# Attention path and feed-forward tail of a gated block: ends added in PSUM, path rows in token order, later unit sums moved to GpSimd

### What does this kernel compute?

```python
x = x + jnp.tanh(g_xattn[0]) * xattn(ctx_1024, layernorm(x))   # x1 below
x = x + jnp.tanh(g_ffn[0]) * ffn(layernorm(x), ...)

def align_one(small, large):          # 256 x 128 each, per batch
    D = pairwise_euclidean(small, large)
    R = dtw_cost(D)                   # r = d + min(up, left, diag)
    i_idx, j_idx, valid = backtrack(R, T_small, T_large)
    contrib = small[i_idx] * valid[:, None]
    return jnp.zeros((T_large, d)).at[j_idx].add(contrib)

def ffn(h, ...):                      # scores are 0 outside a token's own top k
    for e in range(8):
        g, u = h @ gate_w[e].T, h @ up_w[e].T
        out = out + scores[..., e:e + 1] * ((silu(g) * u) @ down_w[e].T)
```

### Which lines change?

- The sums of the two directions' ends are made by four small matmuls a lane in PSUM bank 5, and VectorE reads them there; the copy and two additions on VectorE go. The label of a place is held in the low bits of the place's number, so one shift of one element gives the entry. Lane 7's ends come after the last group of differences, not before it.
- For the last block, the masks of lanes 0 to 3 travel through DRAM in one load instead of four direct moves; lane 6's move is issued by ScalarE one group earlier, lane 7's alone at the end.
- ScalarE reverses columns for the second direction while it makes `upsum`, and makes a reversed copy `turned` of the signs (four instructions instead of one). VectorE then writes each path row directly as float32r in token order; the two ScalarE copies a row go.
- The matmuls that put `x` in PSUM stand before the map matmuls, not between the entry matmul and the path matmuls; five matmuls on zeros there become four, and the maps use four banks instead of six.
- At the end, unit 13 is summed by GpSimd, `down` of tile 40 comes a turn earlier, unit 14 is turned before the last `down`, and `x1` is added by VectorE in the last copy, not by TensorE.

```diff
--- before.py
+++ after.py
@@ -74,7 +74,8 @@
 PART_BANK = 7
 SUM_BANKS = [4, 5]
 SCALED_RING = 3
-MAP_BANKS = 6
+MAP_BANKS = 4
+LAST_ROWS = 4
 
 
 DOWN_LAG = 3
@@ -83,7 +84,7 @@
 WIDE_RING = 3
 UNITS = HALVES * EXPERTS
 V_SCORES, V_WIDE = 4, 9
-SCALE_FIRST = (0, UNITS - 3)
+SCALE_FIRST = (0, UNITS - 3, UNITS - 2)
 MIX = -1
 ORDER = [[0, 0, 1, 1, 2, 2, 3, 3, 4, 4, 5, 5, 6, 6, 7, MIX, 7, MIX, MIX, MIX, MIX],
          [0, 0, 1, 1, 2, 2, MIX, 3, 3, MIX, MIX, 4, 4, MIX, MIX, 5, 5, 6, 6, 7, 7]]
@@ -118,7 +119,7 @@
 def v_down(v):
 
     if v >= V_TOTAL - 4:
-        return V_TOTAL - 1 + max(0, v - (V_TOTAL - 3))
+        return V_TOTAL if v == V_TOTAL - 1 else V_TOTAL - 1
     h, e, m, w = tile_of(v)
     at = v + DOWN_LAG
     if v:
@@ -150,7 +151,7 @@
 
 def summed(u):
 
-    return 0 < u % EXPERTS and u < UNITS - 3
+    return 0 < u % EXPERTS and u < UNITS - 2
 
 
 def mix_pieces(m):
...
@@ -410,11 +411,11 @@
 
             return signs_stored[group % 4], 16 * (group // 4 + 1)
 
-        def mask_load(block):
+        def mask_load(block, lanes=LANES):
 
             src = bass.AP(sign_dram.tensor, (block * BLOCK + 1) * K_ROW,
-                          [[SLOT * K_ROWS * K_ROW, PROBLEMS], [(K_ROWS + LAG) * K_ROW, LANES], [1, BLOCK * K_ROW]])
-            return masks[block:P:BLOCKS].rearrange("g l r j m -> g l (r j m)"), src
+                          [[SLOT * K_ROWS * K_ROW, PROBLEMS], [(K_ROWS + LAG) * K_ROW, lanes], [1, BLOCK * K_ROW]])
+            return masks[block:P:BLOCKS, 0:lanes].rearrange("g l r j m -> g l (r j m)"), src
 
         def last_move(lane):
 
@@ -441,9 +442,9 @@
             return (group - FIRST_LOW,) if 0 <= group - FIRST_LOW < SWEEP_LOWS else ()
 
         meeting = slice(0, PROBLEMS)
-        place, place_label = xnT[meeting, 0, 0:2 * ROWS], xnT[meeting, 0, 2 * ROWS:4 * ROWS]
-        is_best, total = ctxsq[meeting, 0:2 * ROWS], ctxsq[meeting, 2 * ROWS:4 * ROWS]
-        ranked, ends = xnT[meeting, 1, 0:2 * ROWS], xnT[meeting, 1, 2 * ROWS:3 * ROWS]
+        WAYS = 2 * ROWS - 1
+        place, total = xnT[meeting, 0, 0:WAYS], bank[5][meeting, 0:WAYS]
+        is_best, ranked = ctxsq[meeting, 0:WAYS], xnT[meeting, 1, 0:WAYS]
 
         def last_row(lane):
 
@@ -464,7 +465,7 @@
                 if lane * LANE_COLS % P == 0:
                     sp.wait_ge(dist_stored[lane * LANE_COLS // P], 16 * DIRS)
                 sp.dma_start(*lanes_load(lane)).then_inc(lane_in[lane], 16)
-            sp.dma_start(xnT[meeting, 0, :], const_meet).then_inc(table_in, 16)
+            sp.dma_start(xnT[meeting, 0, 0:2 * ROWS], const_meet).then_inc(table_in, 16)
             for lane in range(LANES):
                 sp.wait_ge(lane_in[lane], 16)
             sp.dma_start(c16[:], const16).then_inc(c16_in, 16)
@@ -483,7 +484,9 @@
                     if last_group(block, LANES - 1) == group:
                         sp.wait_ge(*stored(group - 1))
                         sp.dma_start(*mask_load(block)).then_inc(masks_in, 16)
-                for lane in range(LANES - 2):
+                if last_group(BLOCKS - 1, LAST_ROWS - 1) == group:
+                    sp.dma_start(*mask_load(BLOCKS - 1, LAST_ROWS)).then_inc(last_in, 16)
+                for lane in range(LAST_ROWS, LANES - 2):
                     if last_group(BLOCKS - 1, lane) == group + 1:
                         sp.dma_start(*last_move(lane)).then_inc(last_in, 16)
             def score_row(h, e, rows):
...
@@ -529,15 +532,15 @@
             nc.gpsimd.memset(Dk[:, 1:LANE_COLS + 1, :], FAR).then_inc(cleared, 1)
             nc.gpsimd.memset(K[:, 0:2, :, :], 0.0).then_inc(cleared, 1)
 
-            pool.wait_ge(up_label_ready, 1)
+            pool.wait_ge(up_label_ready, 2)
             pool.wait_ge(c16_in, 16)
             pool.wait_ge(labels_ready, 1)
             nc.gpsimd.tensor_tensor(out=upsum[:], in0=upsum[:],
                                     in1=half16(c16, H_EXIT).unsqueeze(1).to_broadcast([P, BLOCK, ROWS]),
                                     op=ALU.add).then_inc(upsum_ready, 1)
             pool.wait_ge(upsum_ready, 1)
-            pool.wait_ge(copied, BLOCK + 1)
-            nc.gpsimd.tensor_tensor(out=exit2[:], in0=upsum[:], in1=signs[:, :, 0, :], op=ALU.mult).then_inc(exit_ready, 1)
+            pool.wait_ge(turned_in, 2)
+            nc.gpsimd.tensor_tensor(out=exit2[:], in0=upsum[:], in1=turned[:], op=ALU.mult).then_inc(exit_ready, 1)
             pool.wait_ge(xn2_ready, TILES)
             nc.gpsimd.memset(actor[32:ACTOR_PAD, :], 1.0).then_inc(actor_ones, 1)
 
...
@@ -643,6 +646,9 @@
                     context_low(group - CTX_LOWS - 1)
             for group in range(FIRST_TURN, GROUPS):
                 sign_group(group)
+                if last_group(BLOCKS - 1, LANES - 2) == group + 1:
+                    sc.wait_ge(signs_ready, 2 * (group + 1))
+                    sc.dma_start(*last_move(LANES - 2)).then_inc(last_in, 16)
                 if group - CTX_LOWS - 1 < BATCH:
                     context_low(group - CTX_LOWS - 1)
                 if group < FIRST_TURN + HIGHS:
@@ -650,8 +656,7 @@
                 for i in sweep_lows(group - 1):
                     move_low(i)
             sc.wait_ge(signs_ready, 2 * GROUPS)
-            for lane in range(LANES - 2, LANES):
-                sc.dma_start(*last_move(lane)).then_inc(last_in, 16)
+            sc.dma_start(*last_move(LANES - 1)).then_inc(last_in, 16)
             for i in range(SWEEP_LOWS, SWEEP_LOWS + GAP_LOWS):
                 move_low(i)
 
...
@@ -670,14 +675,14 @@
             copy_signs(0, slice(1, 2))
             sc.wait_ge(met, 1)
             sc.wait_ge(copied, BLOCK + 1)
-            nc.scalar.activation(upsum[:], signs[:, :, 1, :], ACT.Copy, scale=0.5 * LABEL).then_inc(up_label_ready, 1)
+            def by_token(dst, plane, scale, done):
+                nc.scalar.activation(dst[0:P // 2], signs[0:P // 2, :, plane, :], ACT.Copy, scale=scale).then_inc(done, 1)
+                nc.scalar.activation(dst[P // 2:P], signs[P // 2:P, :, plane, ::-1], ACT.Copy, scale=scale).then_inc(done, 1)
+
+            by_token(upsum, 1, 0.5 * LABEL, up_label_ready)
+            by_token(turned, 0, 1.0, turned_in)
             for i in range(SWEEP_LOWS + GAP_LOWS + BLOCK - 1, len(PIECES)):
                 move_low(i)
-
-            for r in range(BLOCK - 1, -1, -1):
-                sc.wait_ge(traced_ready, BLOCK - r)
-                nc.scalar.activation(path[0:P // 2, r, :], traced[0:P // 2, r, :], ACT.Copy).then_inc(path_ready, 1)
-                nc.scalar.activation(path[P // 2:P, r, :], traced[P // 2:P, r, ::-1], ACT.Copy).then_inc(path_ready, 1)
 
             def roots(h):
                 tiles = slice(h * BATCH, (h + 1) * BATCH)
@@ -724,9 +729,11 @@
                         if h:
                             sc.wait_ge(acc_ready, added(1, h - 1))
                         nc.scalar.activation(mix_sum[:], bank[7][:], ACT.Copy).then_inc(mix_ready, 1)
+                if v == V_TOTAL - 1:
+                    high_part(v - 1)
                 if v < V_TOTAL:
                     silu_tile(v)
-                if 1 <= v <= V_TOTAL:
+                if 1 <= v <= V_TOTAL and v != V_TOTAL - 1:
                     high_part(v - 1)
                 if v == 1:
                     sc.wait_ge(actor_ones, 1)
@@ -836,25 +843,17 @@
             link(nc.vector.memset(lab[:, :, 0:1], 0.0))
             dve.wait_ge(c16_in, 16)
             link(nc.vector.tensor_copy(lab[:, 0, 1:ROWS + 1], half16(c16, H_LABEL)))
-            dve.wait_ge(ends_psum, 2 * LANES)
+            dve.wait_ge(ends_psum, LANES)
             dve.wait_ge(table_in, 16)
-            link(nc.vector.tensor_copy(ends, bank[5][0:PROBLEMS, 0:ROWS]))
-            link(nc.vector.memset(total[:, 2 * ROWS - 1:2 * ROWS], FAR))
-            nc.vector.tensor_tensor(out=total[:, 0:ROWS], in0=ends, in1=bank[5][0:PROBLEMS, ROWS:2 * ROWS], op=ALU.add)\
-                .then_inc(dve_step, 1)
-            steps[0] += 1
-            link(nc.vector.tensor_tensor(out=total[:, ROWS:2 * ROWS - 1], in0=ends[:, 0:ROWS - 1],
-                                         in1=bank[5][0:PROBLEMS, ROWS + 1:2 * ROWS], op=ALU.add))
             link(nc.vector.tensor_reduce(out=cheapest[:], in_=total, axis=AX.X, op=ALU.min))
             link(nc.vector.tensor_scalar(is_best, total, cheapest[:, 0:1], None, ALU.is_equal))
             link(nc.vector.tensor_tensor_reduce(out=ranked, in0=is_best, in1=place, scale=1.0, scalar=0.0,
                                                 op0=ALU.mult, op1=ALU.max, accum_out=top_place[:]))
-            nc.vector.scalar_tensor_tensor(out=ranked, in0=place, scalar=top_place[:, 0:1],
-                                           in1=place_label, op0=ALU.is_equal, op1=ALU.mult,
-                                           accum_out=entry[:, BLOCKS - 1:BLOCKS]).then_inc(met, 1)
+            nc.vector.tensor_scalar(entry[:, BLOCKS - 1:BLOCKS].bitcast(U32), top_place[:].bitcast(U32), 15, None, ALU.logical_shift_left)\
```

(78 more changed lines are left out.)

### What did one profiled run look like?

The page is one execution under the profiler, slowest core; times in us unless marked ns, Lnnn a source line. Parts: engine busy times, 40 slices in busy tenths (PEclk is TensorE's granted clock), DMA queues, the critical chain, the costliest instruction groups (busy, mean ns, idle before and its releaser), DMA issues.

```text
span 245.3 us, 3366 instructions
## 1 busy us (share of the span) xinstructions
PE 200.9 (82%) x869; PEld 142.7 (58%) x869; DVE 199.8 (81%) x881; ACT 124.2 (51%) x227; POOL 33.9 (14%) x27
## 2 busy tenths in 40 slices
PE   7950476665678788935799999999998999999995
PEld 2640444453545456522357568787886778878884
DVE  3872788999999998897795778768899998999973
ACT  3250044657865644790066389655554664555640
POOL 8000000000000000006600010006442220222400
PEclk9995559988999999995589999999999999999999
DMA  6046669821111112000000000042474041411201
GB/s 220 0 127 123 96 239 372 300 80 39 60 55 42 58 42 70 16 0 1 3 0 0 0 0 3 7 128 70 165 203 123 13 116 47 128 43 43 79 9 43
DMA packets 13894, 19.38 MB, mean 79 GB/s; under 512 B 1828, under 2 KB 9508, under 8 KB 13620
## 3 DMA queue, kind: packets, MB, share of 16 engines
q1 hardware_dynamic: 13556, 18.51, 24.9%
q10 hardware_dynamic: 320, 0.67, 0.7%
HBM read 15.27 MB, written 3.83 MB: 78 GB/s over the span
## 4 chain that ended last, share of the span: by engine, by line
PE 48%; DVE 38%; DMA 4%; issue 4%; SPq 2%; ACT 2%; ACTq 0%; DVEq 0%; POOL 0%; POOLq 0%
DVE ring L828 10%; PE bank L1224 9%; PE bank L1226 9%; PE bank L1225 9%; DVE mring L823 7%; DVE mring L821 6%; PE bank L1095 5%; DMA Dk<-dist_dram 3%; DVE act_lo L1025 3%; DVE act L1011 2%; DVE lab L870 2%; DVE junk L882 2%; DVE DT L803 2%; SPq L466 2%; PE bank L1207 2%
## 5 line engine op out<-in xcount | busy, mean ns | idle before, releaser
L1133 PE MATMUL bank<-ring,c 128*128 128x256 f32 (+2 forms) x80 | 26.7, 418 | 30.8 <-DVE ring L828 30.8
L707 ACT ACTIVATE silu<-bank 128x512 f32<-128x512 f32 x42 | 25.0, 599 | 33.1 <-PE bank L1226 33.1
L828 DVE TENSOR_TENSOR_SCAN ring<-mring,Dk 128x33 f32<-128x33 f32 x142 | 32.2, 227 | 8.0 <-DMA Dk<-dist_dram 7.6
L1133 PEld LDWEIGHTS bank<-ring,c 128*128 128x128 f32 x80 | 14.5, 206 | 40.7 <-DVE ring L828 27.1
L603 ACT ACTIVATE K<-bank,c 128x256 f16<-128x256 f32 (+2 forms) x40 | 17.6, 510 | 40.6 <-PE bank L1134 40.6
L1011 DVE TENSOR_TENSOR act<-silu,bank 128x512 f32<-128x512 f32 x42 | 28.7, 685 | 10.2 <-ACT silu L707 7.9
L1025 DVE TENSOR_TENSOR act_lo<-act,act_hi 128x512 fp32r<-128x512 f32 x42 | 34.8, 829 | 0.3 <-ACT act_hi L713 0.3
L1224 PE MATMUL bank<-xT_hi,gu_hi 128*128 128x512 f32 x82 | 33.2, 405 | 0.8 <-DVE act L1016 0.8
L1226 PE MATMUL bank<-xT_hi,gu_lo 128*128 128x512 f32 x82 | 32.6, 398 | 0.0
L1225 PE MATMUL bank<-xT_lo,gu_hi 128*128 128x512 f32 x82 | 32.3, 394 | 0.0
L821 DVE TENSOR_TENSOR mring<-ring 128x32 f32<-128x32 f32 x142 | 27.4, 193 | 5.9
(11 more groups left out here) (185 smaller groups left out, 351.5 us busy)
## 6 DMA issues: line engine op xcount, KB each, us to landing
score_wide<-score_dram SPq DMA_DIRECT2D x16, 256.0 KB, 3.2
gu_w<-w_gu SPq DMA_DIRECT2D x1, 2688.0 KB, 11.4
sign_dram<-K SPq DMA_DIRECT2D x16, 128.0 KB, 1.7
dn_w<-w_down SPq DMA_DIRECT2D x1, 1344.0 KB, 14.9
score_mix<-score_dram SPq DMA_DIRECT2D x8, 160.0 KB, 3.2
dist_dram<-DT SPq DMA_DIRECT2D x4, 256.0 KB, 2.4
Dk<-dist_dram SPq DMA_DIRECT2D x8, 128.0 KB
masks<-sign_dram SPq DMA_DIRECT2D x15, 64.0 KB
```

The source lines that it names most:

```text
L707: nc.scalar.activation(silu[:, v % 2, :], bank[v % 2][:], ACT.Silu).then_inc(silu_ready, 1)
L828: nc.vector.tensor_tensor_scan(out=ring[:, u, :], data0=mring[:, u, :], data1=Dk[:, :, t], initial=FAR, op0=ALU.min, op1=ALU.add)\
L1133: mm(dst, ident, left, start=True, stop=False)
```

### How fast was the old version?

| | |
|---|---|
| time, three runs | 247.27 us (246.37 to 247.51) |
| time of the profiled execution | 247.21 us |
| its span | 245.3 us |
| mean granted TensorE clock | 0.93 of full |
| TensorE (PE) busy | 200.9 us (82%) |
| VectorE (DVE) busy | 199.8 us (81%) |
| ScalarE (ACT) busy | 124.2 us (51%) |
| GpSimd (POOL) busy | 33.9 us (14%) |
| chain that ended last | PE 48%, DVE 38%, DMA 4% |

### What did the forecast say?

The prediction took TensorE to bound both places where the change can shorten the end, the path stage and the tail; 1.85 + 1.3 + 0.3 = 3.4 us off gave 243.9 us, range 242.6 to 246.2.

### Did it help?

Faster: a run takes 0.56% less time than it did.

| | before | changed |
|---|---|---|
| median of 20 runs | 247.64 us (246.37 to 248.16) | 246.06 us (244.86 to 249.91) |
| profiled execution | 247.21 us, span 245.3 us | 245.30 us, span 243.5 us |
| PE / DVE / ACT / POOL busy | 200.9 / 199.8 / 124.2 / 33.9 us | 203.0 / 198.4 / 123.7 / 35.6 us |
| mean granted clock | 0.93 | 0.922 |

The ratio is 0.9944, 95% interval 0.9924 to 0.9963: about 1.4 us faster, where 3.4 us were forecast.

The account below looks back on a forecast made before the run.

Parts of the forecast that it names:

- path 1.85 us: Path stage: x matmuls move ahead and ScalarE's copies go, so the last path matmuls follow VectorE, ending at 132.2, not 134.05.
- tail 1.3: Tail: TensorE loses x1 matmuls (0.86 us) and turns, but VectorE's last low part and scaling set the pace: 1.3 us off.
- labels 0.3: Sweep's end: one ScalarE move less helps, added sync-queue load ahead of lane 5's move takes most back: 0.3 us gained.
- which the forecast held untouched: Stages between the changed places, the look-ups among them, were to stay untouched and shift as a whole.
- if TensorE reaches its full clock soon enough: Path stage: condition for the 1.85 us, keeping up with a row every 1.06 us; four matmuls need 0.93 us at full clock.
- a rival that would make the kernel slower: Path stage: TensorE stays at half clock, 1.86 us a row, rows end near 138.8; about 250.4 us; chance of slower 0.05.
- unit 14's turns: Tail: unit 14's turns, 0.9 us of the 1.35 us, were to leave the stretch behind the last down matmuls.
- the last masks alone release the labels: Sweep's end: VectorE's search becomes shorter, but the last masks, not the search, release the labels; 0.3 us gained there.
- ScalarE's longer upsum and turned signs: ScalarE's work at twice the old 1.91 us for each plane ends near 116, in time for GpSimd's second multiply.

### Why the forecast had the direction right and the size wrong

The change was forecast at 243.9 us, 3.4 us faster, within 242.6 to 246.2 us and at least 0.5% faster with a chance of 0.86. Over 20 runs the median was 246.06 us against 247.64 us and the ratio 0.9944 (0.9924 to 0.9963). The direction held, though the interval does not exclude a gain of less than 0.5%; the size came out at 1.4 us, less than half. The median lies in the range only near its upper end, and none of the three terms (path 1.85 us, tail 1.3, labels 0.3) came out as priced.

**Main cause of the gain.** The path part: VectorE writes each path row in token order itself, and TensorE no longer has the x matmuls between the entry matmul and the first row. With this part alone undone the kernel took 247.96 us, 0.9996 of the kernel before, against 245.79 us and 0.9934 for the changed kernel measured beside it. The tail gives 0.55 us and the labels take 0.5 us back, so these two cancel. By the traces, the direct rows are the half of the path part that counts at full clock: with the two ScalarE copies a row, ScalarE hands the last row over 0.92 us behind VectorE, and the stage takes 11.56 us instead of 10.81.

**Path, forecast 1.85 us.** The forecast took the stage from the entry matmul to the last path matmul from its measured 12.47 us to 10.6 us, where the last row's four matmuls follow VectorE. This step failed because it compared two stages at different clocks. The 12.47 us contain x matmuls at 1.2 GHz (3.35 us), and the 10.6 us suppose 2.4 GHz at the first row. Each order has both states. The new one took 10.67 to 10.86 us in five traces whose first row met the full clock, and 11.50 us in the trace where the clock had just fallen. The old one took 12.47 us at half clock and 11.56 us where the clock was full (its x matmuls then take 1.91 us). At full clock that is 0.75 us (11.56 to 10.81), and 0.97 us between the first two traces (12.47 to 11.50), each with a stretch at half clock. Another 0.30 us comes from the look-ups, which the forecast held untouched: TensorE does the x matmuls at 107.5 to 109.5, the clock is then still full at the first maps, and the first look-up starts 0.48 us behind the labels instead of 0.78. Where the clock had fallen before the maps in spite of the x matmuls (two traces), the look-ups gained 0.1 us only. So about 1.0 to 1.3 us, not 1.85.

**The condition "if TensorE reaches its full clock soon enough".** It was named, and put as a rival that would make the kernel slower. The mechanism is real: without the twelve matmuls on zeros around the entry matmul TensorE idled, the stage took 12.47 us, and the kernel took 247.07 us, 0.9987 of the kernel before, so nearly the whole gain was gone. Its size in the forecast (the path's end at 138.8 instead of 134.05, all eight rows at half clock and 1.86 us each) was too large: a row took 1.71 us at half clock, and the clock came back while TensorE was busy with the path; in the profiled execution it was full again from about 127 on, with six of eight rows' matmuls still to do. The Trainium skill, TensorE: Matmul & The Clock Gate, section "What's actually happening", says the gate's window runs free of the kernel, so that the point of transition varies from run to run; the two traces of the changed kernel, 11.50 and 10.81 us, agree.

**Tail, forecast 1.3 us, measured 0.55 us.** With the old tail put back the stretch from the last gate and up matmul to the last result took 6.99 us again, against 6.44 us. The forecast let TensorE lose x1's matmuls and eight of sixteen turns (transposing matmuls) ahead of the last down product, and unit 14's turns behind it. The step that failed took unit 14's turns off the stretch behind the last down without putting them on the one ahead of it: sixteen turns stand there in both kernels. Ahead, from the last gate and up matmul to the end of the last down, 4.75 us became 4.32: x1's matmuls (0.86 us) and unit 13's turns (0.9 us) go, unit 14's (0.9 us) come, and TensorE waits about 0.3 us for GpSimd's added sum, which takes 1.58 us; the last 0.1 us is not accounted for. Behind, 2.24 us became 2.12 only: unit 14's turns used to fill the time in which VectorE scales unit 15, and now TensorE waits 0.5 us there.

**Labels, forecast 0.3 us earlier, measured 0.5 us later.** The step that failed was that the last masks alone release the labels. Those did come earlier: the first step on them starts 4.82 us after the sweep's end instead of 5.41. But the next step, the scan, needs ScalarE's copy of signs, and ScalarE first makes three moves of low weight parts that wait for TensorE. The change gives TensorE four end matmuls a lane instead of two, with lane 7's behind the last differences, just ahead of those low parts; they start 2.18 us after the sweep instead of 1.73, and the scan comes 6.68 us after it instead of 6.19. Two runs show it: with the old ends and search the labels took 16.42 us instead of 17.04, and with one move less ahead of the copy 15.95 us, which brought the kernel to 244.60 us, 0.9893 of the kernel before. A queue that was hidden behind the masks became the wait.

**What held.** ScalarE's longer upsum and turned signs ended at 116.06, and GpSimd's second multiply started at 116.47 in both kernels. Head and body of the feed-forward are equal to 0.01 us in the two profiled executions.

**What stays open.** What the x move adds to the direct rows: with the x matmuls put back alone the time was 245.66 us and the ratio 0.994, no different from the changed kernel, while its one trace had the slowest path stage of all (12.91 us, at half clock through its x matmuls). At full clock that order would take 10.85 us by an estimate from its matmuls (0.39 + 1.91 + 1.08 + 32 of 0.233 us), no more than the changed kernel's 10.81. The x move alone is thus not shown to gain anything, and no run undoes the direct rows alone. How often each kernel meets which clock is not known either.

### What carries over to other kernels?

When work moves off TensorE's path, price both sides at the same granted clock, for another engine can be what holds the stage at the other clock, and look at which clock the next matmuls will meet once the engine has less to do; one trace shows one of the states. When a transfer that releases a stage is sped up, follow every input of the stage's first instructions, for a queue that was hidden behind the transfer is the next wait. Turns taken from behind a dependent step and put ahead of it are a gain only if something else fills the wait they filled.

### What did the runs show of the hardware that was not expected?

The clock can also fall while TensorE is never idle. In the run with the old ends and search, windows of 4 us near the start of the feed-forward's body read:

```profile
144.00:148.00 4.00, 4.00 (x22) 2.63 (x22) 2.99 (x7) 3.95 (x5) 0.00 (x0) 1.00 0.00 0
148.00:152.00 4.00, 4.00 (x20) 3.42 (x20) 3.06 (x11) 3.15 (x6) 0.00 (x0) 0.72 0.00 0
152.00:156.00 4.00, 4.00 (x21) 3.11 (x20) 3.23 (x9) 2.34 (x5) 0.00 (x0) 0.85 0.02 6
```

By the profile PE is busy all the time, with router and actor matmuls of 8 and 6 columns among the large ones, and the granted clock falls to a mean of 0.72 and 0.85; in the run with one ScalarE move less the same two windows have 0.61 and 0.97. The body took 98.67 us there and 98.72 us in the latter, against 97.11 to 97.18 us in the six traces where the clock stayed full. That is 1.5 us, as much as the whole change is worth. Whether it also makes up part of the spread of most executions of the changed kernel, 244.86 to 247.87 us, is not shown.
